# Cross part and expert part of a three-layer perceiver block: feed-forward residual and bias as TensorE products, combine weights by transfers, norms divided anew

**Trace summary.** The page is one execution under the profiler, slowest core; times in us unless marked ns, Lnnn a source line. Parts: engine busy times, 40 slices in busy tenths (PEclk is TensorE's granted clock), DMA queues, the critical chain, the costliest instruction groups (busy, mean ns, idle before and its releaser), DMA issues.

```text
span 799.0 us, 15736 instructions
## 1 busy us (share of the span) xinstructions
PE 646.9 (81%) x6704; PEld 436.3 (55%) x6704; DVE 483.0 (60%) x1164; ACT 247.4 (31%) x543; POOL 95.1 (12%) x127
## 2 busy tenths in 40 slices
PE   2676890468789999787798699986989799999995
PEld 1433470247678877655597677775534344444442
DVE  4788654577778445557738833558567754445442
ACT  1222420475131432553443034214323122222221
POOL 2344530330000011110200001111020000000000
PEclk9777896685559999988759659966999999999998
DMA  9975013000000000000000050000000000000001
GB/s 346 310 266 193 2 43 63 0 1 2 2 2 3 3 2 1 2 1 2 1 2 2 2 169 2 1 2 1 0 1 0 0 1 8 7 13 0 1 0 27
DMA packets 13318, 29.64 MB, mean 37 GB/s; under 512 B 2272, under 2 KB 7008, under 8 KB 12992
## 3 DMA queue, kind: packets, MB, share of 16 engines
q1 hardware_dynamic: 13248, 28.64, 11.2%
HBM read 26.54 MB, written 2.10 MB: 36 GB/s over the span
## 4 chain that ended last, share of the span: by engine, by line
PE 63%; DVE 26%; ACT 3%; issue 2%; DMA 2%; POOL 2%; SPq 1%; DVEq 0%; POOLq 0%
PE psum L718 7%; PE psum L727 6%; PE psum L713 6%; PE psum L650 5%; PE psum L559 5%; PE psum L525 3%; PE psum L676 3%; PE psum L679 3%; PE psum L586 3%; PE psum L639 2%; PE psum L632 2%; PE psum L429 2%; PE psum L536 2%; PE psum L510 2%; DVE yr L1225 2%
## 5 line engine op out<-in xcount | busy, mean ns | idle before, releaser
L890 ACT ACTIVATE arena<-psum 128x512 f32<-128x512 f32 x68 | 40.5, 597 | 139.4 <-PE psum L713 124.3
L1307 DVE TENSOR_TENSOR arena<-psum,arena 128x512 f32<-128x512 f32 x64 | 44.2, 691 | 57.9 <-PE psum L718 54.7
L727 PE MATMUL psum<-arena,wed_sb 128*128 128x512 f32 x128 | 67.2, 606 | 0.0
L1311 DVE TENSOR_TENSOR arena<-psum,arena 128x512 f32<-128x512 f32 x64 | 44.3, 692 | 27.6 <-PE psum L727 27.4
L745 ACT ACTIVATE arena<-psum 128x512 f32<-128x512 f32 x56 | 33.3, 600 | 67.2 <-PE psum L525 38.5
L525 PE MATMUL psum<-arena 32*64 32x128 f32 x1024 | 42.3, 329 | 6.1 <-ACT arena L745 3.8
L910 POOL TENSOR_TENSOR rstd<-ve,neg_half 128x4 f32<-128x4 f32 x44 | 46.8, 1063 | 3.5
L909 POOL TENSOR_TENSOR ve<-ss,eps_rms 128x4 f32<-128x4 f32 x20 | 4.5, 223 | 343.1 <-ACT yr L784 249.7
L525 PEld LDWEIGHTS psum<-arena 32*64 32x64 f32 x1024 | 37.1, 166 | 12.1 <-ACT arena L745 5.3
L429 PE MATMUL psum<-ident,yn 128*128 128x128 f32 x72 | 14.9, 363 | 34.7 <-DVE yn L988 29.2
L718 PE MATMUL psum<-yT,weu_sb 128*128 128x512 f32 x68 | 36.4, 618 | 6.9 <-DVE arena L1307 6.7
(11 more groups left out here) (291 smaller groups left out, 1351.5 us busy)
## 6 DMA issues: line engine op xcount, KB each, us to landing
arena<-in_ctx_t SPq DMA_DIRECT2D x16, 514.0 KB, 6.3
arena<-in_ctx_z SPq DMA_DIRECT2D x16, 512.0 KB, 8.1
XA<-in_x SPq DMA_DIRECT2D x1, 1024.0 KB, 5.0
zlast<-in_ctx_last SPq DMA_DIRECT2D x4, 256.0 KB, 15.5
x_mid<-XA SPq DMA_DIRECT2D x2, 512.0 KB, 2.6
X<-x_mid SPq DMA_DIRECT2D x16, 64.0 KB
weg_sb<-in_we_gate SPq DMA_DIRECT2D x2, 512.0 KB, 6.3
weu_sb<-in_we_up SPq DMA_DIRECT2D x2, 512.0 KB, 6.9
```

Source lines behind the costliest of these rows:

```text
L727: pe.matmul(x3, wed_sb[:, (p - 1) % (NPAIR + 1), :], act_a[pr], start=(p == 0), stop=False, skip_group_check=True).then_inc(x_down[pr], 1)
L890: act.activation(act_g[pr], banks[4 * pr], ACT.Silu).then_inc(x_silu[pr], 1)
L1307: dve.tensor_tensor(act_gu[pr], banks[4 * pr + 1], act_g[pr], ALU.mult).then_inc(x_gu[pr], 1)
L1311: dve.tensor_tensor(act_a[pr], banks[4 * pr + 2], act_gu[pr], ALU.mult).then_inc(x_a[pr], 1)
```

**Old kernel.**

| what | before |
|---|---|
| median time, 3 runs | 801.89 us |
| the profiled execution: its time, its span | 800.73 us, 799.0 us |
| TensorE busy, span | 646.9 us (81%) |
| VectorE, ScalarE, GpSimd busy | 483.0, 247.4, 95.1 us |
| share of the chain that ended last: TensorE, VectorE | 63%, 26% |
| SyncE's wait for A's attention outputs, 0 to 100 us | 31.1 us in 7 waits |
| DMA busy at 0 to 30, 30 to 60, 60 to 80 us | 0.96, 0.84, 0.51 |
| VectorE busy in 60 to 80 us | 16.64 of 20 us |
| TensorE busy in 580 to 680, 680 to 740 us | 88.07 of 100, 60.00 of 60 us |
| granted TensorE clock (share of full): mean; 170 to 250; 680 to 740 us | 0.847; 0.66; 1.00 |

**Task.**

```python
def cross(y, Z):                      # Z: 257 context rows of each sequence
    y = layernorm(y + attention(y, y, y, causal=True),  g1, beta1)
    y = layernorm(y + attention(y, Z, Z, causal=False), g2, beta2)
    h = relu(y @ w1 + b1)             # 128 -> 512
    return layernorm(y + h @ w2 + b2, g3, beta3)

def delta(x):                         # 2 layers, 8 heads of 16, 256 steps
    for l in range(2):
        x = x + delta_attn(rmsnorm(x, norm1_w[l]))
        g, y = split(rmsnorm(x, norm2_w[l]) @ Wg[l])   # 2 x 352
        x = x + silu(g) * y @ Wd[l]
    return rmsnorm(x, final_norm_w)

def experts(h):                       # 32 experts of width 64, and a shared one
    combine = top8_of_4_groups(sigmoid(h @ gate_w.T))  # [rows, 32]
    a = silu(h @ w_gate) * (h @ w_up) * combine        # per expert
    return sum_experts(a @ w_down) + shared(h)

x = x + cross(layernorm(x), ctx)
x = x + delta(layernorm(x))
x = x + experts(layernorm(x))
```

**Modification.**

- The second feed-forward product takes two more terms into its accumulation: the transposed activations against the identity (the residual), and a row of ones against the bias row. VectorE's and GpSimd's additions of them go, and with them the second scale and shift on GpSimd.
- The norms `nm1` and `nm2`, and the copies of the transposed probabilities, move from VectorE to ScalarE. GpSimd forms the shift for them.
- The last norm of the cross part becomes two fused operations for each tile; the result goes home group by group, partly issued by ScalarE.
- The first norm of the delta part gets its factor from the variance, without squares and a second sum.
- The combine weights are stored to memory and loaded back, broadcast over the partitions, for two pairs of experts at a time in two buffers for each stream. The product with `spread` and the splitting of the weights go. The gate product alternates between two banks.
- Eight products that only kept TensorE busy (`dense` at `lout`) go, and `XTURNS` changes.

```diff
@@ -77,7 +77,7 @@
          "nm2", "up0", "up1", "dn", "nm3"]
-XTURNS = "AABAAABAABAABBAAABAABABAABABBBABBBBBABABABBABB"
+XTURNS = "AABAABABBABAAAAAABABABABAABABBAABBBABBBABABBBB"
@@ -389,15 +402,15 @@
             for pr in range(2):
-                half = slice(pr * NT * D, (pr + 1) * NT * D)
-                sp.wait_ge(x_done[pr], NU)
-                sp.dma_start(x_mid[:, half], XA[:, half]).then_inc(x_out, 16)
-                sp.wait_ge(x_out, 16 * (pr + 1))
-                for a in range(NA):
-                    for s2 in range(2):
-                        p0 = s2 * T + a * NJ + pr * NT
-                        sp.dma_start(X[p0:p0 + NT, :].rearrange("j (t d) -> j t d", d=D),
-                                     x_mid[a * S + s2:(a + 1) * S:2, half].rearrange("t (j d) -> j t d", d=D)).then_inc(x_home, 16)
+                for u in range(NU):
+                    g = pr * NU + u
+                    sp.wait_ge(x_done[pr], u + 1)
+                    sp.dma_start(gcols(x_mid, g), gcols(XA, g)).then_inc(x_out[u], 16)
+                for u in range(NU):
+                    sp.wait_ge(x_out[u], 16 * (pr + 1))
+                    for a in range(NA):
+                        for s2 in range(2 - pr):
+                            sp.dma_start(*home(pr * NU + u, a, s2)).then_inc(x_home, 16)
@@ -408,7 +421,30 @@
+            def load_shares(pr, k):
+                u, q = divmod(k, NSH)
+                for b in range(2):
+                    sp.dma_start(share[pr][k % 2][b * EI:(b + 1) * EI, :],
+                                 shares[pr * NU + u, b:b + 1, q * PER * GW:(q + 1) * PER * GW].partition_broadcast(EI)).then_inc(
+                                     share_in[pr][k % 2], 16)
             for kind, l, pr in STEPS:
+                if kind == "ec":
+                    sp.wait_ge(e_cf, (pr + 1) * NU)
+                    for u in range(NU):
+                        g = pr * NU + u
+                        for b in range(2):
+                            sp.dma_start(shares[g, b:b + 1, :].rearrange("o (p t) -> (o p) t", t=GW),
+                                         cf[g][b:E:2, :]).then_inc(e_home, 16)
+                    sp.wait_ge(e_home, 16 * 2 * NU * (pr + 1))
+                    for k in range(2):
+                        load_shares(pr, k)
+                if kind in ("x0", "x1") and l >= 0 and l % PER == PER - 1:
+                    k = int(kind[1]) * NSH + l // PER + 2
+                    if k < NU * NSH:
+                        sp.wait_ge(x_a[pr], nth(kind, l) + 1)
+                        load_shares(pr, k)
@@ -507,9 +543,13 @@
                             for c in range(FFC):
-                                last = pe.matmul(banks[bank + (2 - 2 * u)][:, jj * D:(jj + 1) * D],
+                                pe.matmul(banks[bank + (2 - 2 * u)][:, jj * D:(jj + 1) * D],
                                                  hT[g][:, c, jj * D:(jj + 1) * D],
-                                                 w2_sb[:, c, :], start=(c == 0), stop=(c == FFC - 1))
+                                                 w2_sb[:, c, :], start=(c == 0), stop=False)
+                            pe.matmul(banks[bank + (2 - 2 * u)][:, jj * D:(jj + 1) * D], zT[g][:, jj * D:(jj + 1) * D],
+                                      ident[:, :], start=False, stop=False)
+                            last = pe.matmul(banks[bank + (2 - 2 * u)][:, jj * D:(jj + 1) * D], ones[:, :],
+                                             rowv[0:1, B2, :], start=False, stop=True)
@@ -606,8 +646,6 @@
                     elif kind == "lout":
-                        if u == 0:
-                            dense(banks[bank + 2], 8)
@@ -702,26 +740,22 @@
                         p, n = l, nth(kind, l)
-                        x0, x1, x2, x3 = (banks[4 * pr + k] for k in range(4))
+                        x1, x3 = banks[4 * pr + 1], banks[4 * pr + 3]
...
                             pe.wait_ge(e_cf, (pr + 1) * NU)
-                        else:
-                            pe.wait_ge(x_silu[pr], n)
+                        elif n >= 2:
+                            pe.wait_ge(x_silu[pr], n - 1)
...
                             pe.wait_ge(experts_in[w // EC], 16 * 3)
-                        pe.matmul(x0, weg_sb[:, w, :], yT[g][:, :], start=True, stop=True).then_inc(x_gate[pr], 1)
+                        pe.matmul(banks[4 * pr + 2 * (n % 2)], weg_sb[:, w, :], yT[g][:, :], start=True, stop=True).then_inc(x_gate[pr], 1)
...
                         if p >= 0:
-                            if p == 0:
-                                pe.wait_ge(e_c3, g + 1)
-                                pe.wait_ge(e_mid, g + 1)
                             pe.wait_ge(x_a[pr], n)
-                            pe.matmul(x2, spread[:, p * P:(p + 1) * P], c3[g], start=True, stop=True).then_inc(x_comb[pr], 1)
@@ -756,6 +790,18 @@
                                    accum_out=rsum[pr][:, n:n + 1]).then_inc(at_exp[pr], 1)
+                if kind[0] == "c" and kind[1] != "r" and 1 <= int(kind[1:]) <= NT:
+                    m = int(kind[1:]) - 1
+                    act.wait_ge(a_tr[pr], 2 * NU + m + 1)
+                    copy(pcT[:, m, :], banks[bank + 2][:, 0:2 * P]).then_inc(at_pT[pr], 1)
+                for u in range(NU):
+                    g = pr * NU + u
+                    if kind in ("nm1", "nm2"):
+                        act.wait_ge(a_rstd[pr], int(kind[2]) * NU + u + 1)
+                        for jj in range(GT):
+                            last = act.activation(yn[g][:, jj, :], r[g][:, jj, :], ACT.Identity, bias=shift[g][:, jj:jj + 1],
+                                                  scale=rstd[g][:, jj:jj + 1])
+                        last.then_inc(a_norm[pr], 1)
@@ -785,6 +831,10 @@
+            for u in range(NU):
+                act.wait_ge(x_out[u], 32)
+                for a in range(NA):
+                    act.dma_start(*home(NU + u, a, 1)).then_inc(x_home, 16)
@@ -793,11 +843,8 @@
                     b0, b1 = banks[bank], banks[bank + 1]
-                    if kind == "n1":
-                        if l == 0:
-                            act.wait_ge(q_r, i + 1)
-                        else:
-                            act.wait_ge(r2_ready, i - NG + 1)
+                    if kind == "n1" and l > 0:
+                        act.wait_ge(r2_ready, i - NG + 1)
@@ -887,7 +932,7 @@
                             act.wait_ge(x_gu[pr], routed(n))
-                        act.activation(act_g[pr], banks[4 * pr], ACT.Silu).then_inc(x_silu[pr], 1)
+                        act.activation(act_g[pr], banks[4 * pr + 2 * (n % 2)], ACT.Silu).then_inc(x_silu[pr], 1)
@@ -920,32 +967,33 @@
                     for k, norm_kind in enumerate(("st0", "sar", f"cr{u}", "dn")):
-                        if kind == norm_kind:
+                        if kind == norm_kind and k in (0, 3):
...
                             rsqrt(st, g, mv[g][:, :, 1], GT, eps_ln, a_rstd[pr])
-                    if kind in ("nm1", "nm2"):
-                        k = int(kind[2])
-                        pool.wait_ge(a_norm[pr], k * NU + u + 1)
-                        g_, b_ = ((G1, BE1), (G2, BE2))[k - 1]
-                        affine(g, g_, b_, st, a_scaled[pr])
-                        if k == 2:
-                            pool.wait_ge(a_scaled[pr], NU + 2 * u + 1)
-                            pool.tensor_tensor(r[g], y[g], bc(rowv[:, B2:B2 + 1, :], [P, GT, D]),
-                                               ALU.add).then_inc(a_scaled[pr], 1)
-                    if kind == "nm2" and u == NU - 1:
-                        for k in range(NU):
-                            x_g = gcols(XA, pr * NU + k).rearrange("p (j c) -> p j c", j=GT)
-                            pool.tensor_tensor(x_g, x_g, bc(rowv[:, BE3:BE3 + 1, :], [P, GT, D]),
-                                               ALU.add).then_inc(a_scaled[pr], 1)
+                        elif kind == norm_kind:
+                            pool.wait_ge(a_var[pr], k * NU + u + 1)
+                            pool.tensor_tensor(shift[g][:, :], mv[g][:, :, 0], minus[:, :], ALU.mult)
+                            st.after(pool.tensor_tensor(ve[g][:, :], mv[g][:, :, 1], eps_ln[:, :], ALU.add))
+                            st.after(pool.tensor_tensor(rstd[g][:, :], ve[g][:, :], neg_half[:, :], ALU.pow))
+                            pool.tensor_tensor(shift[g][:, :], shift[g][:, :], rstd[g][:, :], ALU.mult).then_inc(a_rstd[pr], 1)
+                    if kind == "nm1":
+                        pool.wait_ge(a_norm[pr], NU + u + 1)
+                        affine(g, G1, BE1, st, a_scaled[pr])
+                    if kind == "c9":
+                        pool.wait_ge(a_norm[pr], NU)
+                        x_g = gcols(XA, g).rearrange("p (j c) -> p j c", j=GT)
+                        pool.tensor_tensor(x_g, x_g, bc(rowv[:, BE3:BE3 + 1, :], [P, GT, D]),
+                                           ALU.add).then_inc(a_scaled[pr], 1)
...
```

(116 more changed lines are left out.)

3 lines of the change are left out of this document (removed).

**Forecast.** The prediction took VectorE and TensorE to carry most of the cross part's chain and TensorE alone the expert part's. It summed 801.9 - 10 - 9 + 2 to about 785 us and predicted 784 us, between 769 and 797.

**Outcome.** Run time went down by 4.4%.

The kernel after takes 767.0 us (median of 4 runs, 765.58 to 768.01), the kernel before 802.49 us beside it: a ratio of 0.9556, 95% interval [0.9536, 0.9577]. It is 35.5 us faster, about twice what was forecast, and outside the range of 769 to 797 us.

What follows compares the result with a forecast made beforehand.

Steps and rivals of the forecast that it cites:

- Expert part: Expert part, TensorE alone on the chain: about 55 weight products go, 12 us, less 3 us: 9 us shorter.
- the weights' way through memory: Expert part, before the first routed pair: the weights' round trip costs perhaps 3 us, much of it behind the other stream.
- First norm of the delta part: Start of the delta part: its first norm loses its squares, 3 us back.
- Filler products ahead of the inverse: Before the inverse comes back: products mostly in idle time go; the clock granted afterwards may be lower, 2 us more.
- Cross part: Cross part to its end: 5 us shorter; with what follows it, 10 us shorter.
- The residual and the bias: Second feed-forward products of the cross part: 8 added TensorE products for every 16, on the chain, add 7 us.
- three blocks of norms off the chain: Cross part: three blocks like the 5.16 us one leave the chain, about 13 us, with 3 us given back.
- Transfers home: End of the cross part: transfers home in smaller pieces, 6.14 us before, give 2 us back.
- The strongest way to a slower kernel: Share transfers late at every second pair, lower clock in solving stages, 7 us of added products: about 810 us; slower 0.07.

**Why the prediction was wrong.**

The direction was right and the size half: 18 us forecast, 35.5 us measured (ratio 0.9556, [0.9536, 0.9577]). The main cause of the outcome is the expert part: for most of it TensorE alone carries the chain, and without the weight product it is 17.6 us shorter, half of the whole. The next is the first norm of the delta part, 9.2 us. The terms of the sum, one by one:

- **Expert part, forecast 9 us, measured 17.6.** The bound was right: the period went from 2.80 to 2.57 us, by the 0.22 us of the weight product. The step that failed is the deduction. I counted 55 of 64 products and took 3 us off for the weights' way through memory. With the expert part of the change alone on the kernel before, the part is 16.6 us shorter, more than all 64 products can give (14.1 us); where the other 2.5 us come from was not tried. The first round trip stands on the chain with 10 us, but it replaces the splitting of the weights: from the end of A's routing to B's final norm it takes 13.7 us where it took 14.2. VectorE waits for weights 1.3 us in all. A second bank for the gate product brings nothing that shows: with one bank the part takes 191.2 us, and kernels with two banks take 191.1 us at the same granted clocks. The last 1.0 of the 17.6 us goes with the clock: from 30 to 50 us into the part it was 1.00 in the kernel after and 0.91 in the other two.
- **First norm of the delta part, forecast 3 us, measured 9.2.** I priced the squares of one stream. With the squares put back the first squares' sum of the heads starts 9.8 us later and the kernel takes 778.85 us rather than 767.0. The first 4.9 us are stream A's squares and the second power. Of the other 4.9, 4.0 are stream B's squares and norm, which stood in ScalarE's and VectorE's queues ahead of stream A's work; in 0.9 the projection takes longer, 7.49 rather than 6.56 us, at a lower granted clock.
- **Filler products ahead of the inverse, forecast a loss of 2 us by a lower clock, measured a gain of about 4.** I held them to stand in idle time, which the view of their tile does not show. They stood on the chain in three places of four, 7.1 us in all, and ran at a granted clock of 0.50 in one of them. Put back, they make the kernel 7.2 us slower (774.18 us; 6.7 us by the traces). Of the 6.7 us, 3.6 arise between the first filler and B's final norm, which is as much as the 3.7 us that the rest of the delta part gained. The other 3.1 lie where no filler runs and the granted clock is lower. The clock did not fall without them: its mean is 0.865 without and 0.858 with the fillers.
- **Cross part, forecast 5 us to its end, measured 4.8.** This is right only in the net, by luck. The residual and the bias were forecast at 7 us; leaving both out makes the kernel 13.0 us faster (754.04 us), so they cost nearly twice that, 0.83 us for each of 16 tiles. The estimate took each added product as one of the old ones, 7.15 us for 64 pieces; the bias product takes 0.41 us a pair where the residual takes 0.22, and the products beside them become slower. The forecast also took 13 us for three blocks of norms off the chain, with the length of one of them (5.16 us) at hand. Against the 13 us that the residual and the bias cost, the rest of the cross part gains about 18 us (4.7 and 13.5 to the arrival of the rows), not 12. Of this 6.9 us come from the two norms on ScalarE: put back on VectorE, the rows are home so much later. How the other 11 us divide between GpSimd's dropped work, the copies on ScalarE, the last norm and the new order of the steps was not tried. TensorE's mean granted clock over the cross part was also higher, 0.92 against 0.84, and no run holds that apart.
- **Transfers home, forecast 2 us, measured nothing.** From the last store to the first use it takes 11.4 us before and after. The last transfer still lands 6.11 us after its issue, as it did in 6.14, though it is half as large.

With the squares, the fillers or the norms put back, the expert part is 2.2 us longer as well, 191.1 us rather than 188.9, though its code is the same. In all three the granted clock was 0.83 from 10 to 20 us into the part and 0.91 from 30 to 50 us, where the kernel after had 1.00. What makes the clock fall there is not shown. So 2.2 us of what each of these three steps cost when put back go with the lower clock and not with the step's own work.

The strongest way to a slower kernel, weights landing late at every second pair, didn't occur: a transfer takes 3.9 us to land at the median where two periods of one stream are 5.1 us even when it runs alone.

**What to carry to other kernels.**

Where one engine carries a long stretch without a pause, taking a small operation from its loop is worth the whole of its time on the chain (here 0.22 us in each period of 2.80), and a transfer can take its place as long as it lands within the time that two buffers cover. Look up in the chain of waits each operation that is to go, filler or small norm, rather than in totals: work of one stream that stands in an in-order queue ahead of the other stream's is paid by both. A product added on TensorE to save an elementwise operation is priced by its own pieces, and the gain elsewhere must be larger than that; here the residual and bias cost 13 us of the 18 that the cross part gained. Before a difference of 1 or 2 us is put down to an edit, compare the granted clock of the same stretch in both traces: here one stretch of the same code took 188.9 us or 191.1 us with it.

**What the runs showed of the hardware.**

- A float32 product whose stationary operand has one row (128x128 result, pair of pieces) takes 0.41 us in the chain, nearly twice the 0.22 us of the same product with 128 rows. The eight pieces of the second feed-forward product (L546) that follow it take 1.09 us; the eight at the head of a block, with no one-row product ahead of them, take 0.89. The granted clock was 1.00 throughout. L549 is the residual with 128 rows, L551 the bias with one:

```profile
104.31 0.89 PE psum L546 x8
105.20 0.22 PE psum L549 x2
105.42 0.41 PE psum L551 x2
105.83 1.09 PE psum L546 x8
```

  Why is open; no run changed the one-row operand alone.
- VectorE's subtract-and-multiply on 128x128 took 0.34 us at the median and 1.42 us at the most, and a block of eight of them took 5.16 us while three of GpSimd's operations of 1.27 us ran beside it. The view of their line in the kernel before, with shortest, median and longest ns:

```profile
L982 DVE TENSOR_SCALAR yn<-yr,mv,rstd x16: 334/342/1418, 28.0 to 75.0; 128x128 f32<-128x128 f32 x16
L982 DVE TENSOR_SCALAR act_o<-R,mv,rstd x16: 314/340/1431, 49.2 to 97.6; 128x128 f32<-128x128 f32 x16
```

The Trainium skill, in "SBUF — State Buffer", section "Terms", says of the port pair which these two engines share that the loser "fully blocks". The numbers agree: most products keep their length, and the longest is 1.08 us longer, nearly one whole GpSimd operation.

- 17 MB of broadcast weights came in during the expert part at some 87 GB/s (all transfers of that stretch), most of them under a fully busy TensorE, and its products kept their 0.86 us.
